# Cross-attention, state-space and expert layer: transposed context in four transfers, its low parts all on VectorE, the first query rounded between quarters

### Which function is being tuned?

```python
q = (text_hidden @ Wq).reshape(B, T_text, N_HEADS, HEAD_DIM).transpose(0, 2, 1, 3)
k = (vision_tokens @ Wk).reshape(B, T_vis, N_KV_HEADS, HEAD_DIM).transpose(0, 2, 1, 3)
v = (vision_tokens @ Wv).reshape(B, T_vis, N_KV_HEADS, HEAD_DIM).transpose(0, 2, 1, 3)
k = jnp.repeat(k, GROUPS, axis=1)
v = jnp.repeat(v, GROUPS, axis=1)
scores = jnp.einsum('bhtd,bhsd->bhts', q, k) / scale
mask = vision_mask[:, None, None, :]
scores = jnp.where(mask, scores, -jnp.inf)
attn = jax.nn.softmax(scores, axis=-1)
attn = jnp.nan_to_num(attn, nan=0.0)
out = jnp.einsum('bhts,bhsd->bhtd', attn, v)
out = out.transpose(0, 2, 1, 3).reshape(B, T_text, N_HEADS * HEAD_DIM)
return out @ Wo
...
x = x + _L0_xattn_ref(_layernorm(x, axis=-1), ctx_1024, mask_BxS2_bf1, ...)
x = x + _L0_attn_ref(_layernorm(x, axis=-1), ...)
x = x + _L0_ffn_ref(_layernorm(x, axis=-1), ...)
```

### Which lines change?

The transposed context is transferred in four quarters, each with a semaphore of its own. ScalarE rounds quarters 0 and 1, then the first query, then quarters 2 and 3. VectorE makes all four low parts and the query's low part between the second and the third; GpSimd makes none. Ahead of the first weight product 14 unread matmuls stand in place of 10, and 4 more stand behind it. The helper `low_copy` of VectorE, which now makes all low parts, was there before and is shown with the kernel.

```diff
@@ -57,7 +57,7 @@
 HT_GROUP = (0, 1, 2, 2, 3, 3)
 EPS = 1e-5
 
-WARM_START, WARM_Q, WARM_OUT, WARM_SSM, WARM_TURN, WARM_STEPS, WARM_SILU, WARM_Y, WARM_MOE = 10, 4, 6, 22, 5, 2, 16, 2, 13
+WARM_START, WARM_FOLD, WARM_Q, WARM_OUT, WARM_SSM, WARM_TURN, WARM_STEPS, WARM_SILU, WARM_Y, WARM_MOE = 14, 4, 4, 6, 22, 5, 2, 16, 2, 13
 
 
 def cross_attention_ssm_moe(nc, x, live_row, ctx, ctx_t, mask, wqk, wvo, wv_t, win_t, small_by_row, small_by_head, wout_t, w1, w2, out):
@@ -207,7 +207,7 @@
 
 
         x_in, mask_in, vec_in = sem("x_in"), sem("mask_in"), sem("vec_in")
-        ctxT_in = [sem(f"ctxT_in{h}") for h in range(2)]
+        ctxT_in = [sem(f"ctxT_in{j}") for j in range(NB)]
         ctx_in, wvo_in = sem("ctx_in"), sem("wvo_in")
         wqk_in = [sem(f"wqk_in{buf}") for buf in range(2)]
         win_in, wout_in, w1_in, w2_in, out_sent = sem("win_in"), sem("wout_in"), sem("w1_in"), sem("w2_in"), sem("out_sent")
@@ -215,7 +215,6 @@
         const_set, const_ok, skip_ok, wout_ok = sem("const_set"), sem("const_ok"), sem("skip_ok"), sem("wout_ok")
         ctxT_high, ctxT_low, ctx_high, ctx_low = (sem(n) for n in ("ctxT_high", "ctxT_low", "ctx_high", "ctx_low"))
         pen_ok = [sem(f"pen_ok{half}") for half in range(2)]
-        ctxT_low2 = sem("ctxT_low2")
         wvo_high, wvo_split = sem("wvo_high"), sem("wvo_split")
         bn_done, mv_ok, var_ok, rstd_ok, xn_ok = (sem(n) for n in ("bn_done", "mv_ok", "var_ok", "rstd_ok", "xn_ok"))
         xnT_ps, xnT_ok, x1_ok, ahead_exp = (sem(n) for n in ("xnT_ps", "xnT_ok", "x1_ok", "ahead_exp"))
@@ -265,9 +264,9 @@
         @block.sync
         def _(sp):
             sp.dma_start(x_sb[:], x).then_inc(x_in, 16)
-            for half in range(2):
-                cols = slice(half * S // 2, (half + 1) * S // 2)
-                sp.dma_start(ctxT_raw[:, cols], ctx_t[:, cols]).then_inc(ctxT_in[half], 16)
+            for j in range(NB):
+                cols = slice(j * BANK, (j + 1) * BANK)
+                sp.dma_start(ctxT_raw[:, cols], ctx_t[:, cols]).then_inc(ctxT_in[j], 16)
             sp.dma_start(mask_u8[:], mask.partition_broadcast(P)).then_inc(mask_in, 16)
             sp.dma_start(wqk_sb[:, 1], wqk[1]).then_inc(wqk_in[1], 16)
             sp.dma_start(ctx_raw[:], ctx.rearrange("(n p) v -> p n v", p=P)).then_inc(ctx_in, 16)
@@ -335,13 +334,6 @@
                     pool.wait_ge(y_ok, 2 * s + h + 1)
                     pool.tensor_tensor(yacc[:], yacc[:], y_new[:, h], ALU.add).then_inc(y_ok, 1)
 
-            def low_ctxT(j):
-                pool.wait_ge(ctxT_high, j + 1)
-                js = slice(j * BANK, (j + 1) * BANK)
-                pool.tensor_tensor(ctxT_lo[:, js], ctxT_raw[:, js], ctxT_hi[:, js].bitcast(F32), ALU.subtract).then_inc(ctxT_low, 1)
-
-            for j in (0, 2, 3):
-                low_ctxT(j)
             pool.memset(yacc[:], 0.0).then_inc(y_ok, 1)
             pool.wait_ge(ctx_in, 16)
             for half in range(2):
@@ -428,7 +420,7 @@
                 if j == 0 and n % 2 == 0:
                     pe.wait_ge(qkhi_ok, n // 2 + 1)
                 if n == 0:
-                    pe.wait_ge(ctxT_low2 if j == 1 else ctxT_low, max(j, 1))
+                    pe.wait_ge(ctxT_low, j + 1)
                 if n > 0:
                     pe.wait_ge(masked, 4 * (n - 1) + j + 1)
                 cols, js = slice((n % 2) * P, (n % 2 + 1) * P), slice(j * BANK, (j + 1) * BANK)
@@ -606,6 +598,7 @@
             pe.wait_ge(const_ok, 1)
             keep_clock(tr_ps[:, 1], WARM_START)
             fold_weights(0)
+            keep_clock(tr_ps[:, 1], WARM_FOLD)
             pe.wait_ge(xn_ok, 1)
             for k in range(KT):
                 last = nc.tensor.transpose(tr_ps[:, 0, k * P:(k + 1) * P], xn[:, k * P:(k + 1) * P], ident[:])
@@ -823,7 +816,7 @@
                 nc.scalar.copy(qk_hi[:, p % 2], misc_ps[:, 0:2 * P]).then_inc(qkhi_ok, 1)
 
             def high_ctxT(j):
-                act.wait_ge(ctxT_in[j // 2], 16)
+                act.wait_ge(ctxT_in[j], 16)
                 js = slice(j * BANK, (j + 1) * BANK)
                 nc.scalar.copy(ctxT_hi[:, js], ctxT_raw[:, js]).then_inc(ctxT_high, 1)
 
@@ -835,10 +828,11 @@
             nc.scalar.copy(folded(0), sc_ps[:, 0, 0:KT * P].rearrange("p (k d) -> p k d", k=KT)).then_inc(fold_ok[0], 1)
             act.wait_ge(xnT_ps, 1)
             nc.scalar.copy(xnT[:], tr_ps[:, 0, 0:KT * P].rearrange("p (k t) -> p k t", k=KT)).then_inc(xnT_ok, 1)
-            for j in range(3):
+            for j in range(2):
                 high_ctxT(j)
             high_qk(0)
-            high_ctxT(3)
+            for j in range(2, NB):
+                high_ctxT(j)
 
             act.wait_ge(mask_in, 16)
             act.wait_ge(const_set, 8)
@@ -1036,9 +1030,12 @@
 
             dve.wait_ge(fold_ps, 2)
             nc.vector.tensor_copy(folded(1), sc_ps[:, 1, 0:KT * P].rearrange("p (k d) -> p k d", k=KT)).then_inc(fold_ok[1], 1)
-            js = slice(BANK, 2 * BANK)
-            low_copy(ctxT_lo[:, js], ctxT_raw[:, js], ctxT_hi[:, js], ctxT_high, 2, ctxT_low2)
-            low_qk(0)
+
+            for j in range(NB):
+                js = slice(j * BANK, (j + 1) * BANK)
+                low_copy(ctxT_lo[:, js], ctxT_raw[:, js], ctxT_hi[:, js], ctxT_high, j + 1, ctxT_low)
+                if j == 1:
+                    low_qk(0)
             dve.wait_ge(mask_in, 16)
             nc.vector.tensor_scalar(pen[:, 0:S // 2], mask_u8[:, 0:S // 2], -1.0, -MASKED, ALU.add, ALU.mult).then_inc(pen_ok[0], 1)
             for n in range(NU):
```

### What did one profiled run look like?

One profiled execution on the slowest core, in us unless ns is written; L12 is line 12 of the kernel. 1 busy time (PEld: TensorE's weight loads), 2 busy tenths in 40 slices (PEclk: granted clock), 3 DMA queues, 4 the chain that ended last, 5 costly groups with the idle time before them and its releaser, 6 DMA issues.

```text
span 182.7 us, 3140 instructions; the slowest of 8 cores (180.6 to 182.7 us)
## 1 busy us (share of the span) xinstructions
PE 170.3 (93%) x1163; PEld 145.7 (80%) x1163; DVE 117.5 (64%) x383; ACT 101.9 (56%) x179; POOL 56.2 (31%) x71
## 2 busy tenths in 40 slices
PE   5739999999999999999999999999999999998972
PEld 4628888888888988898898888888889898985540
DVE  0347897669496758757794868497775545853541
ACT  2451768374658656584747485657648530764540
POOL 2348996024003600640091028004601331042000
PEclk9987999999999999999999999999999999999999
DMA  5995799602300040023005000200013880000000
GB/s 147 257 287 183 257 428 302 240 5 64 84 0 2 9 138 0 0 69 80 0 0 135 12 0 2 72 0 4 12 59 88 307 291 11 4 0 0 4 0 7
DMA packets 5347, 16.25 MB, mean 89 GB/s; under 512 B 724, under 2 KB 1748, under 8 KB 4948
## 3 DMA queue, kind: packets, MB, share of 16 engines
q1 hardware_dynamic: 5188, 15.72, 27.7%
q10 hardware_dynamic: 144, 0.33, 0.5%
HBM read 16.02 MB, written 0.03 MB: 88 GB/s over the span
## 4 chain that ended last, share of the span: by engine, by line
PE 85%; DMA 5%; DVE 4%; issue 2%; POOL 1%; ACT 1%; SPq 0%; POOLq 0%; DVEq 0%
PE tr_ps L450 15%; PE pv_ps L463 14%; PE sc_ps L436 8%; PE sc_ps L440 8%; PE sc_ps L437 8%; PE pv_ps L469 7%; DMA ctxT_raw<-in_ctx_t 5%; PE misc_ps L418 3%; PE sc_ps L463 2%; PE misc_ps L425 2%; PE sc_ps L664 2%; PE sc_ps L769 2%; PE misc_ps L400 1%; PE misc_ps L401 1%; PE misc_ps L399 1%
## 5 line engine op out<-in xcount | busy, mean ns | idle before, releaser
L783 ACT CAST pt<-tr_ps 128x512 fp32r<-128x512 f32 x64 | 36.7, 588 | 45.4 <-PE tr_ps L450 45.4
L1013 DVE TENSOR_TENSOR pt<-tr_ps,pt 128x512 fp32r<-128x512 f32 x64 | 43.4, 688 | 16.7 <-ACT pt L783 16.7
L1002 DVE CUSTOM_DVE_ANT_0 probs<-sc_ps,pen 128x512 f32<-128x512 f32 x64 | 43.3, 686 | 16.8 <-issue 16.7
L463 PE MATMUL pv_ps<-pt,ctx_hi 128*128 128x512 f32 x112 | 43.9, 418 | 0.0
L450 PE MATMUL tr_ps<-ident,probs 128*128 128x128 f32 x256 | 37.4, 273 | 0.1
L450 PEld LDWEIGHTS tr_ps<-ident,probs 128*128 128x128 f32 x256 | 30.6, 140 | 6.1 <-issue 1.0
L788 ACT ACTIVATE probs<-probs,nmax 128x2048 f32<-128x2048 f32 x16 | 32.2, 2010 | 4.7 <-DVE nmax L1007 4.1
L436 PE MATMUL sc_ps<-ctxT_hi,qk_hi 128*128 128x512 f32 x64 | 29.0, 454 | 3.4 <-ACT qk_hi L823 3.4
L469 PE MATMUL pv_ps<-pt,ctx_lo 128*128 128x256 f32 x112 | 31.3, 280 | 0.0
L329 POOL TENSOR_TENSOR outT_lo<-outT,outT_hi 128x256 fp32r<-128x256 f32 x7 | 5.1, 729 | 81.4 <-ACT outT_hi L796 81.4
L440 PE MATMUL sc_ps<-ctxT_hi,qk_lo 128*128 128x512 f32 x64 | 25.9, 404 | 0.0
(11 more groups left out here) (211 smaller groups left out, 227.5 us busy)
## 6 DMA issues: line engine op xcount, KB each, us to landing
w_sb<-in_w SPq DMA_DIRECT2D x1, 3072.0 KB, 12.8
w_sb<-in_w SPq DMA_DIRECT2D x1, 2992.0 KB, 20.1
wvo_sb<-in_wvo SPq DMA_DIRECT2D x8, 320.0 KB, 3.2
wqk_sb<-in_wqk SPq DMA_DIRECT2D x7, 320.0 KB, 5.1
win<-in_win_t SPq DMA_DIRECT2D x1, 1288.0 KB, 12.0
ctxT_raw<-in_ctx_t SPq DMA_DIRECT2D x2, 512.0 KB, 7.7
wout<-in_wout_t SPq DMA_DIRECT2D x1, 512.0 KB, 9.3
wqk_sb<-in_wqk ACTq DMA_DIRECT2D x1, 320.0 KB, 3.5
```

Source lines behind the costliest of these rows:

```text
L463: nc.tensor.matmul(pv_bank(s).rearrange("p (z h t) -> p z h t", z=2, h=2)[:, :, heads], ctx_hi[:, t], pt[s % 2][:, t].rearrange("p (z h t) ...
L783: nc.scalar.copy(pt[(m // 2) % 2][:, 4 * g:4 * g + 4, c:c + P], tr_ps[:, g % 2].rearrange("p (s t) -> p s t", s=4)).then_inc(turned_hi, 1)
L1002: nc.vector.tensor_tensor_reduce(probs[:, n % 2, js], sc_ps[:, j], pen[:, js], SCALE, -3e38, ALU.add, ALU.max, mx[:, n % 2, j:j + 1]).then ...
L1013: nc.vector.tensor_tensor(buf[:, t4, 2 * P + c:3 * P + c], tr_ps[:, g % 2].rearrange("p (s t) -> p s t", s=4), buf[:, t4, c:c + P].bitcast ...
```

### What were the times without the change?

| | us |
|---|---|
| time, median of 3 runs (lowest, highest) | 183.92 (183.81, 184.54) |
| profiled execution, its own time | 184.4 |
| its span on core 4, the slowest | 182.7 |
| spans of cores 0, 1, 2, 3 | 181.9, 180.9, 180.7, 181.6 |
| spans of cores 4, 5, 6, 7 | 182.7, 182.2, 180.6, 180.8 |
| granted TensorE clock, cores 4 and 2 | 0.991, 1.000 |
| busy on core 4: TensorE, VectorE, ScalarE, GpSimd | 170.3, 117.5, 101.9, 56.2 |

### Faster or slower?

Change in run time: -0.57%.

| | before | after |
|---|---|---|
| median of 20 executions, us | 184.55 | 183.24 |
| lowest, highest | 183.81, 187.11 | 182.73, 184.75 |
| profiled execution: its time, its slowest span | 184.4, 182.7 (core 4) | 184.75, 183.0 (core 6) |

The ratio after to before is 0.9943, 95% interval 0.9922 to 0.9965: the changed kernel is about 1.05 us faster. (The medians differ by a little more, 0.9929. The execution that was profiled after the change is one of the long ones of its 20, so its slowest core does not show the gain; its other cores do.

The account below looks back on a forecast made before the run. It took the wait for transposed context on the slowest core as the bound: 0.7 us from an earlier first exponential, up to 1 from the clock, taken as 1.2; 183.92 - 1.2 = 182.7 us, range 181.5 to 184.1.

Parts of the forecast that it names:

- a filled gap keeps the clock high: TensorE's 3.44 us idle stretch on core 4 gets filled, so its granted clock, 0.55 before, may stay high.
- quarters one and two arrive in time for two banks before 11 us: With quarters one and two cast and given their low pass, TensorE can run two banks of scores before 11 us.
- VectorE's low pass, estimated at 0.69 us: VectorE's low pass, 1.34 us with GpSimd at work beside it, was estimated at 0.69 us alone.
- The sum over VectorE: Path to first exponential: last quarter 11.5, cast 0.6, low pass 0.7, penalty 1.26, four masks 2.7, maximum 0.2: about 17.0.
- 0 to 0.4 us was forecast: Core 2, without the idle, low-clock stretch, starts its first exponential at 15.93 and should gain only 0 to 0.4 us.
- The slowest core's first exponential, forecast at 17.0 us: On the slowest core, core 4, the first exponential moves from 17.70 to about 17.0 us, a gain of 0.7.
- The up to 1 us for the second unit: If the clock also stays high, the second unit's scores gain up to 1 us more.
- The loss that was feared: Smaller packets and later last quarter delay penalty and masks 1.5 us, low clock over second unit: 185 us; chance slower 0.11.

Follow-up runs that it names:

- one later run: Changed kernel with the low parts of quarters 0, 2 and 3 given back to GpSimd; ratio to the kernel before 0.996 (0.9925 to 0.9995).

### Why was the prediction right in its time, and what it missed on the way?

**The main cause.** The change made the kernel 0.57% faster (ratio 0.9943, 0.9922 to 0.9965); the forecast was 1.2 of 183.92 us, or 0.65%. Two effects are shown.

First, the first query is rounded ahead of the third quarter's cast, so TensorE more often has scores to make while it waits for context, and a stretch at a low clock becomes rarer: of the cores of all executions, 81 of 280 had one before and 24 of 256 after (their mean clock over the span is 0.993 or lower). With the query put back behind the third cast, and all else as changed, it was 26 of 96 again, and the ratio 0.997 (0.9939 to 1.0001).

Second, GpSimd makes no low parts while VectorE works, and the cores without that stretch are 0.8 to 0.9 us shorter (181.29 us before, 180.37 and 180.49 after). With the low parts put back on GpSimd these cores took 181.00 us and the ratio was 0.996 (0.9925 to 0.9995). The time is that of the slowest of eight cores, so the second effect needs the first: VectorE's low parts alone, in the kernel before, shortened the cores without the stretch to 180.59 us and left the time where it was (1.0008, 0.9974 to 1.0043), because every execution still had a core with the stretch. The first does not seem to need the second, since with the low parts on GpSimd, and the added unread matmuls kept, the ratio stayed below 1.

A third part is open: with 10 unread matmuls ahead and none behind, as before, and all else as changed, the ratio was 0.997 (0.9936 to 1.0004) and the cores without the stretch took 180.75 us, though no more cores had it (13 of 96). The intervals of the single parts overlap, so their shares of the 0.57% are not settled; the counts of the low stretch and the spans of the other cores are what tell the two effects apart.

**The low clock follows the idle TensorE: right in kind.** The prediction said that a filled gap keeps the clock high. In the two traces every core that fell to about half clock had stood idle before its first scores: 3.44 us in the one before, 2.78 and 2.71 us in the two after. The length of the gap alone does not decide it: with the unread matmuls of before two cores fell after 1.58 and 1.92 us, while after the change one stayed high after 1.97 us. The filling went less far than was said. The prediction took it that quarters one and two arrive in time for two banks before 11 us. On five of the eight cores after the change the first scores did start by 10.1 us, but on the slowest, core 6, the cast of the second quarter started only at 11.08 us, when its data had landed, no sooner than that of the third before (11.12); TensorE idled 2.71 us, and the clock was 0.50 from 13.85 to 17.20. The four transfers are not what helped: with two halves and all else as changed the ratio was 0.9945 and 12 of 96 cores had the stretch.

The Trainium skill, page "DMA: Bandwidth & Descriptors", section "Queues, rings and completion order", says that a copy is split across up to 16 rings of its queue and that copies issued by one engine need not complete in the order of issue. Here that was not what made the second late: in the trace after the change the four landed in the order of issue on all eight cores, on core 6 at 6.8, 11.1, 11.7 and 12.3 us. It is the second, issued 0.46 us behind the first, that landed 4.3 us behind it; why it did stays open.

**VectorE's low pass, estimated at 0.69 us: right.** It took 0.69 on the slowest core after the change, 1.34 on that of before.

**The sum over VectorE: a term was mis-sized, and a wait was left out.** The sum took 1.26 us for the penalty pass from the row of before. That row, like that of the low pass, held a wait for GpSimd: the pass takes 0.69 us once GpSimd is idle. The same holds for 1.45 us on core 0 before, where the pass started at 13.13 and GpSimd's own passes ran to 13.78. The sum also put nothing for the last low part, which GpSimd delivered late. On core 2, for which 0 to 0.4 us was forecast, TensorE waited for it before the fourth bank of scores, so the fourth mask pass started 0.3 us later than at the pace of the others; after the change no core waits for GpSimd there. TensorE of core 2 before:

```profile
14.00 0.50 PE L436 MATMUL sc_ps<-ctxT_hi,qk_hi 128*128 128x512 f32 x1 [0.46 <-POOL ctxT_lo L341]
```

Both together are the 0.9 us by which 4.40 us on that core, from the start of the penalty pass to the first exponential, became 3.52, and the cores with a high clock gained 0.8 to 0.9 us in the mean. On core 0 only the penalty pass counts. Its chain begins with the wait for the mask; the longest pieces of the chain of waits of core 0, before and then after, start and duration (the second piece, which the profile calls issue, is the penalty pass):

```profile
2.16 10.94 DMA mask_u<-in_mask
13.17 1.46 issue
```

```profile
3.11 10.21 DMA mask_u<-in_mask
13.38 0.70 issue
```

The mask arrives 0.2 us later after the change and the penalty pass is 0.76 shorter, which leaves 0.55: the first exponential starts at 16.86 instead of 17.41, and the span of that core is 181.2 instead of 181.9. The Trainium skill, page "SBUF — State Buffer", section "Who interferes with whom", says that a VectorE instruction with two SBUF inputs, or in a 2-port mode, contends with GpSimd for a shared pair of ports, and that the one that issues second is blocked until the other ends. The trace with the low parts back on GpSimd agrees, in both orders: with GpSimd busy to 12.95 the penalty pass, started at 11.70, ended 0.80 us after it; and where the penalty pass started 0.04 us first, it took 0.69 us and GpSimd's low pass 1.78 instead of 1.27.

**The slowest core's first exponential, forecast at 17.0 us: wrong.** On core 6 it started at 17.56, against 17.70 on the slowest core before. The sum had the last quarter land at 11.5, and after a cast and a low pass it started the penalty pass at 12.8. But the last quarter landed at 12.3, and VectorE, which had the low parts of quarter two, of the query and of quarter three to make first, from 11.73 on, got to that of quarter four some 0.2 us after its cast, so the penalty pass started at 13.88. (It could not have started before 13.2, when the mask landed, for which the sum had no term; on cores 0, 2, 5 and 7 it was the mask that set this start.) That costs 1.1 us more than the sum had; the shorter penalty pass gives 0.57 back, and the fourth mask pass then waited 0.2 us for TensorE at its low clock. The up to 1 us for the second unit did not come on that core either: its second exponential started at 22.49, against 22.20 before. So the nearness of the total to 1.2 us is in part luck. It came by another way than this sum: the slowest core was not freed of its low clock, but an execution met such a core less often (33 of 35 executions before, 16 of 32 after), and without one it took 183.0 us in the mean, with one 184.1. The forecast time, 182.7 us, lies 0.5 below the measured 183.24 since the three runs of before that it started from had a median of 183.92, and 20 executions have 184.55.

**The loss that was feared did not come.** The later last quarter and a clock that falls over the second unit were to give 185 us; the highest of 20 executions was 184.75 us, and their median 183.24. The single pieces of it are there on core 6 (a penalty pass 1.5 us later than before, a low clock up to 17.20), in an execution that took that 184.75 us.

### What carries over to other kernels?

A VectorE pass that runs beside GpSimd's may hold a wait in its duration: before a row is used in a sum, look whether GpSimd was at work at the same time, and whether it still will be. Where the slowest of several cores sets the time, count how many cores of many executions have the bad event, and judge a change by that and by the rest of the cores; here moving the low parts alone shortened two thirds of the cores by 0.7 us and brought no gain in time that could be measured. An in-order engine that casts data as they land should do the work that others wait for ahead of the first cast whose data may be late. An engine that takes over passes from another gets them in its own queue: add up all that stand ahead of the pass that matters, for the case in which the data of the first come late.

### What did the runs show of the hardware?

- A 128x1024 penalty pass of VectorE took 0.69 us with GpSimd idle, and from 1.26 to 1.52 us before the change and 2.05 us in one later run when it started during a GpSimd pass; a 128x512 low pass took 0.69 and 1.34 us. A GpSimd low pass took 1.27 us, and 1.78 when it started 0.04 us after the penalty pass.
- TensorE's granted clock fell to 0.50 after idle stretches of 2.7 and 2.8 us, and stayed at 1.00 on another core after 1.97 us; with the query after the third quarter it fell to 0.50 on a core that had idled 2.02 us, and with the unread matmuls of before on cores that had idled 1.58 and 1.92 us.
- At the start of the span four 128x128 products took 1.22 or 1.23 us on eight cores behind 10 unread matmuls and 0.61 to 1.06 us on eight behind 14, though the granted clock in the records is 1.00 in both stretches: there the duration tells more than the record.
- Four transfers of 256 KB, issued 0.46 us apart, landed at 6.8, 11.1, 11.7 and 12.3 us on one core and at 6.5, 7.2, 8.9 and 9.7 us on another of the same execution.
